# Where the softmax maxima are subtracted: a TensorE matmul into PSUM, or a VectorE subtraction into SBUF ahead of the transposes

**Profile.** How to read it: one execution, slowest core, us unless ns; L and a number is a source line. 1 busy time by engine, 2 the same in 40 slices (tenths; PEclk the granted TensorE clock), 3 DMA queues, 4 the chain that set the end, 5 groups by cost and what they waited for, 6 DMA issues and landing times.

```text
span 1519.2 us, 42229 instructions
## 1 busy us (share of the span) xinstructions
PE 1390.8 (92%) x14552; PEld 1091.2 (72%) x14552; DVE 1156.3 (76%) x2339; ACT 1249.1 (82%) x2290; POOL 1082.9 (71%) x1212
## 2 busy tenths in 40 slices
PE   5756999999999999999999999999999999999984
PEld 3435777777777777777777777777777777777763
DVE  6864777788777877777887778777788777877752
ACT  4654788888888889888888888988888888899873
POOL 2473777777787777777778777777777787777752
PEclk9776999999999999999999999999999999999996
DMA  5311111001000110110001001111111111111100
GB/s 157 117 42 42 26 26 26 21 21 24 21 21 17 24 24 21 24 24 21 21 22 26 21 21 39 38 35 38 35 34 38 34 21 31 38 38 35 38 19 21
DMA packets 158418, 50.91 MB, mean 34 GB/s; under 512 B 122803, under 2 KB 157598, under 8 KB 158366
## 3 DMA queue, kind: packets, MB, share of 16 engines
q1 hardware_dynamic: 149918, 46.03, 12.8%
q10 hardware_dynamic: 8448, 4.20, 0.9%
HBM read 12.46 MB, written 8.39 MB: 14 GB/s over the span
## 4 chain that ended last, share of the span: by engine, by line
PE 31%; ACT 28%; DVE 14%; issue 14%; POOL 4%; DVEq 1%; ACTq 0%; POOLq 0%
ACT L882 5%; DVE ss L978 3%; DVE rot L968 3%; ACT L935 3%; PE p_s L1203 3%; ACT L940 3%; ACT hn L865 2%; ACT sq L790 2%; ACT probs L820 2%; PE p_t L1165 2%; PE p_t L1280 2%; POOL rs L728 2%; ACT v_own L799 2%; PE p_s L1220 2%; PE p_k L1231 2%
## 5 line engine op out<-in xcount | busy, mean ns | idle before, releaser
L702 POOL TENSOR_TENSOR qk_n<-rot 128x1024 f32<-128x1024 f32 x128 | 305.9, 2389 | 43.7 <-DVE rot L968 42.6
L711 POOL TENSOR_TENSOR qk_n<-qk_n,rn 128x1024 f32<-128x1024 f32 x128 | 243.9, 1905 | 12.2
L812 ACT ACTIVATE e<-p_s 128x512 f32<-128x512 f32 x256 | 150.1, 600 | 94.9 <-PE p_s L1212 94.1
L999 DVE TENSOR_REDUCE mx<-p_s 128x4 fp32r<-128x512 f32 x256 | 167.3, 685 | 73.2 <-PE p_s L1203 72.5
L968 DVE TENSOR_TENSOR rot<-p_key,turns 128x1024 f32<-128x1024 f32 x128 | 155.6, 1216 | 11.0 <-ACT sq L790 11.0
L719 POOL TENSOR_TENSOR oT_lo<-oT,oT_hi 128x512 fp32r<-128x512 f32 x128 | 163.7, 1290 | 0.3 <-ACT oT_hi L834 0.3
L978 DVE TENSOR_REDUCE ss<-sq 128x16 f32<-128x1024 f32 x128 | 155.4, 1214 | 7.9 <-ACT sq L790 4.4
L968 DVE TENSOR_TENSOR rot<-p_q,turns 128x1024 f32<-128x1024 f32 x128 | 154.9, 1210 | 6.6 <-ACT sq L790 5.8
L1220 PE MATMUL p_s<-ident,e 128*128 128x128 f32 x1024 | 150.3, 274 | 9.3 <-ACT e L812 9.3
L820 ACT COPY probs<-p_s 128x512 f32<-128x512 f32 x256 | 144.0, 611 | 7.4 <-PE p_s L1220 7.3
L1220 PEld LDWEIGHTS p_s<-ident,e 128*128 128x128 f32 x1024 | 120.9, 140 | 34.4 <-ACT e L812 19.1
(11 more groups left out here) (191 smaller groups left out, 4292.5 us busy)
## 6 DMA issues: line engine op xcount, KB each, us to landing
v_mix<-v_own SPq DMA_DIRECT2D x224, 128.0 KB, 2.6
u<-in_u SPq DMA_DIRECT2D x16, 256.0 KB, 3.0
first_sums<-u ACTq DMA_DIRECT2D x16, 256.0 KB, 2.3
acc<-first_sums SPq DMA_DIRECT2D x16, 256.0 KB, 3.2
out<-acc SPq DMA_DIRECT2D x16, 256.0 KB, 2.7
wqkv_raw<-in_wqkv SPq DMA_DIRECT2D x2, 768.0 KB
w_raw<-in_w SPq DMA_DIRECT2D x2, 341.0 KB
wo_raw<-in_wo SPq DMA_DIRECT2D x2, 256.0 KB
```

The lines of the kernel that those rows point to most:

```text
L702: nc.gpsimd.tensor_tensor(qk_n[:, r % 2].rearrange("p a (h d) -> p a h d", h=2), rot[:, 0].rearrange("p a (h d) -> p a h d", h=2), rot_swa ...
L711: nc.gpsimd.tensor_tensor(qk_n[:, r % 2], qk_n[:, r % 2], rn[:, r % 2].unsqueeze(2).to_broadcast([P, 2 * HEADS, DH]), ALU.mult).then_inc(q ...
L812: nc.scalar.activation(e[g][:, :, :].rearrange("p j c -> p (j c)"), p_s[g][:, :, :].rearrange("p j c -> p (j c)"), ACT.Exp, scale=QK_SCALE ...
L999: nc.vector.tensor_reduce(mx[:, g, :], p_s[g][:, :, :], AX.X, ALU.max).then_inc(max_done[g], 1)
```

**Timings so far.**

| | before |
|---|---|
| median of 3 runs | 1521.5 us |
| profiled execution, its own time | 1521.33 us |
| its span | 1519.2 us |
| TensorE matmul (PE) busy | 1390.8 us, 92%, 14552 instructions |
| TensorE weight load (PEld) busy | 1091.2 us, 72% |
| ScalarE (ACT) busy | 1249.1 us, 82% |
| VectorE (DVE) busy | 1156.3 us, 76% |
| GpSimd (POOL) busy | 1082.9 us, 71% |
| chain that ended last | PE 31%, ACT 28%, DVE 14%, issue 14%, POOL 4% |
| granted TensorE clock, mean | 0.97 |

**Reference program.**

```python
def _layer(x, wqkv, qs, ksc, wo, lg, lb, w1, b1, w2, b2):
    q, k, v = jnp.split(shift_token(x) @ wqkv, 3, axis=-1)      # 8 heads of 64
    q = l2norm(q) * qs
    k = l2norm(k) * ksc
    q, k = rotary_xpos(q, k)
    o = local_attention(q, k, v)
    x = x + o @ wo
    h = layernorm(shift_token(x)) * lg + lb
    a, g = jnp.split(h @ w1 + b1, 2, axis=-1)
    return x + (a * jax.nn.gelu(g, approximate=False)) @ w2 + b2

def local_attention(q, k, v):      # windows of 64, each sees itself and the one before
    sim = jnp.einsum('bhwid,bhwjd->bhwij', bq * 8.0, bk)
    sim = jnp.where(mask, -jnp.finfo(sim.dtype).max, sim)
    attn = jax.nn.softmax(sim, axis=-1)
    return jnp.einsum('bhwij,bhwjd->bhwid', attn, bv)
```

**Patch.** VectorE now subtracts the row maxima from p_s and writes the differences to SBUF (below). TensorE transposes the differences into p_s instead of the exponentials, and the exponential reads the transposed differences and writes probs directly. The matmul with minus_ident, the buffer e and the copy of the transposed exponentials are gone. The copy of the transposed q from p_t to qT goes from VectorE to ScalarE.

```diff
-    mx = sb("mx", [P, 2, PAIRS], F32R)
-    e = [sb(f"e{g}", [P, PAIRS, P]) for g in range(2)]
+    mx = sb("mx", [P, 2, PAIRS])
+    below = [sb(f"below{g}", [P, PAIRS, P]) for g in range(2)]
...
+        def copy_q(b, r):                                   # ScalarE; was tensor_copy on VectorE
+            after_tile(act, q_turned, b, r)
+            after_tile(act, s_done[0], b, r - 1)
+            after_tile(act, s_done[1], b, r - 1)
+            nc.scalar.copy(qT[:, :, :].rearrange("p j c -> p (j c)"), p_t[:, :]).then_inc(qT_ready, 1)
...
         def exp(b, r, g):
-            after_tile(act, sub_done[g], b, r)
-            nc.scalar.activation(e[g][:, :, :].rearrange("p j c -> p (j c)"),
-                                 p_s[g][:, :, :].rearrange("p j c -> p (j c)"), ACT.Exp, scale=QK_SCALE).then_inc(e_ready[g], 1)
-        def copy_probs(b, r, g):
-            after_tile(act, e_turned[g], b, r)
-            after_tile(act, pv_done[g], b, r - 1)
-            nc.scalar.copy(probs[g][:, :, :], p_s[g][:, :, :]).then_inc(p_ready[g], 1)
+            after_tile(act, s_turned[g], b, r)
+            after_tile(act, pv_done[g], b, r - 1)
+            nc.scalar.activation(probs[g][:, :, :].rearrange("p j c -> p (j c)"),
+                                 p_s[g][:, :, :].rearrange("p j c -> p (j c)"), ACT.Exp, scale=QK_SCALE).then_inc(p_ready[g], 1)
...
+        def subtract(b, r, g):                              # VectorE
+            after_tile(dve, max_done[g], b, r)
+            after_tile(dve, s_turned[g], b, r - 1)
+            nc.vector.tensor_tensor(below[g][:, :, :], p_s[g][:, :, :], mx[:, g, :].unsqueeze(2).to_broadcast([P, PAIRS, P]),
+                                    ALU.subtract).then_inc(sub_done[g], 1)
...
-        def subtract_maxima(b, r, g):                       # TensorE
-            after_tile(pe, max_done[g], b, r)
-            nc.tensor.matmul(p_s[g][:, :, :], w["minus_ident"][:, :], mx[:, g, :].unsqueeze(2).to_broadcast([P, PAIRS, P]),
-                             start=False, stop=True, skip_group_check=True).then_inc(sub_done[g], 1)
-        def turn_probs(b, r, g):
-            after_tile(pe, e_ready[g], b, r)
+        def turn_scores(b, r, g):
+            after_tile(pe, sub_done[g], b, r)
             for j in range(PAIRS):
-                last = nc.tensor.transpose(p_s[g][:, j, :], e[g][:, j, :], w["ident"][:, :])
-            last.then_inc(e_turned[g], 1)
+                last = nc.tensor.transpose(p_s[g][:, j, :], below[g][:, j, :], w["ident"][:, :])
+            last.then_inc(s_turned[g], 1)
```

```diff
+            copy_q(s - 1, 3)
+            copy_k(s - 1, 3)
+            exp(s - 1, 2, 1)
+            exp(s - 1, 2, 0)
+            gelu(s - 2, layer, 0)
+            round_o(s - 1, 1)
+            square(s, 2, 1)
+            act.preload_act_table_set(EXP_TABLES)
+            log_norms(s, 1)
+            first_norms(s, 1)
+            gelu(s - 2, layer, 1)
+            round_gated(s - 2, 0)
+            copy_k(s, 0)
+            copy_v(s, 2)
+            round_gated(s - 2, 1)
+            copy_o(s - 1, 2)
+            square(s, 2, 0)
+            gelu(s - 2, layer, 2)
+            act.preload_act_table_set(EXP_TABLES)
+            exp(s - 1, 3, 1)
+            round_gated(s - 2, 2)
```

More of the change, by code:

```diff
@@ L748, in step @@
         def step(s, layer):
-            rest_of_o(s - 2, 1)
+            normalise(s - 1, 1)
             add_turns(s - 1, 2)
@@ L759, in step @@
             normalise(s - 1, 3)
-            rest_of_o(s - 1, 0)
             add_turns(s, 0)
@@ L763, in step @@
             normalise(s, 0)
+            rest_of_o(s - 1, 0)
+            add_turns(s, 1)
             inverse_norms(s, 1)
             rest_of_gated(s - 2, 0)
-            add_turns(s, 1)
-            normalise(s, 1)
+            rest_of_o(s - 1, 1)
             rest_of_gated(s - 2, 1)
@@ L806, in copy_k @@
             nc.scalar.copy(kT[:, :, tile], p_k[:, :].rearrange("p (j c) -> p j c", j=PAIRS)).then_inc(kT_ready, 1)
+        def copy_q(b, r):
+            if not there(b):
+                return
+            after_tile(act, q_turned, b, r)
+            after_tile(act, s_done[0], b, r - 1)
+            after_tile(act, s_done[1], b, r - 1)
+            nc.scalar.copy(qT[:, :, :].rearrange("p j c -> p (j c)"), p_t[:, :]).then_inc(qT_ready, 1)
         def exp(b, r, g):
@@ L893, in step @@
         def step(s, layer):
-            round_o(s - 2, 1)
-            square(s - 1, 2, 0)
-            act.preload_act_table_set(EXP_TABLES)
+            exp(s - 2, 3, 0)
+            copy_q(s - 1, 0)
+            round_o(s - 2, 2)
+            copy_v(s - 1, 3)
+            square(s - 1, 3, 1)
+            copy_o(s - 2, 3)
+            log_norms(s - 1, 2)
+            round_o(s - 2, 3)
             exp(s - 1, 0, 0)
+            first_norms(s - 1, 2)
             exp(s - 1, 0, 1)
             copy_k(s - 1, 1)
-            round_o(s - 2, 2)
@@ L917, in step @@
-            square(s, 0, 0)
+            copy_q(s - 1, 1)
+            square(s - 1, 3, 0)
+            split_rounded(s, layer)
+            copy_h2(s - 2)
+            copy_o(s - 1, 0)
+            square(s, 0, 0)
+            square(s, 0, 1)
+            log_norms(s - 1, 3)
+            exp(s - 1, 1, 1)
             first_norms(s - 1, 3)
             copy_k(s - 1, 2)
-            copy_o(s - 1, 0)
-            square(s, 0, 1)
-            round_o(s - 1, 0)
-            layernorm(s - 2)
-            copy_v(s, 0)
+            exp(s - 1, 1, 0)
@@ L925, in step @@
+            layernorm(s - 2)
+            copy_q(s - 1, 2)
+            copy_v(s, 0)
+            log_norms(s, 0)
+            round_hn(s - 2)
+            square(s, 1, 1)
+            first_norms(s, 0)
+            round_o(s - 1, 0)
+            copy_o(s - 1, 1)
+            copy_v(s, 1)
+            square(s, 1, 0)
+            copy_q(s - 1, 3)
+            copy_k(s - 1, 3)
             exp(s - 1, 2, 1)
-            round_hn(s - 2)
             exp(s - 1, 2, 0)
-            copy_v(s, 1)
             gelu(s - 2, layer, 0)
-            square(s, 1, 1)
@@ L1079, in step @@
         def step(s, layer):
+            rotate(s - 1, 3, layer, 1)
+            weighed_mean(s - 1, 0, 0)
+            rotate(s - 1, 3, layer, 0)
+            weighed_mean(s - 1, 0, 1)
+            sum_squares(s - 1, 3)
+            add_to_x(s - 2, layer)
+            maxima(s - 1, 1, 1)
+            maxima(s - 1, 1, 0)
+            subtract(s - 1, 1, 1)
+            statistics(s - 2)
             clip(s - 1, 3)
[L1081 to L1084, removed]
             variances(s - 2)
+            subtract(s - 1, 1, 0)
+            rotate(s, 0, layer, 1)
             rotate(s, 0, layer, 0)
[L1087 to L1091, removed]
             sum_squares(s, 0)
             clip(s, 0)
-            copy_q(s - 1, 3)
+            weighed_mean(s - 1, 1, 1)
             weighed_mean(s - 1, 1, 0)
+            rest_of_hn(s - 2)
+            maxima(s - 1, 2, 1)
+            subtract(s - 1, 2, 1)
+            maxima(s - 1, 2, 0)
+            subtract(s - 1, 2, 0)
+            rotate(s, 1, layer, 1)
+            rotate(s, 1, layer, 0)
             sum_squares(s, 1)
-            rotate(s, 1, layer, 0)
+            weighed_mean(s - 1, 2, 1)
             clip(s, 1)
-            weighed_mean(s - 1, 2, 1)
-            maxima(s - 1, 3, 1)
             weighed_mean(s - 1, 2, 0)
@@ L1103, in step @@
             maxima(s - 1, 3, 0)
-            rotate(s, 1, layer, 1)
             gated_values(s - 2, layer, 1)
-            copy_q(s, 0)
+            maxima(s - 1, 3, 1)
+            subtract(s - 1, 3, 0)
+            subtract(s - 1, 3, 1)
+            rotate(s, 2, layer, 1)
+            gated_values(s - 2, layer, 2)
+            sum_squares(s, 2)
+            rotate(s, 2, layer, 0)
             weighed_mean(s - 1, 3, 1)
             weighed_mean(s - 1, 3, 0)
-            gated_values(s - 2, layer, 2)
+            clip(s, 2)
             maxima(s, 0, 0)
             maxima(s, 0, 1)
-            rotate(s, 2, layer, 1)
-            rotate(s, 2, layer, 0)
-            copy_q(s, 1)
+            subtract(s, 0, 0)
+            subtract(s, 0, 1)
             add_ffn(s - 2, layer)
-            sum_squares(s, 2)
-            clip(s, 2)
             add_result(s - 2, layer)
[L1119 to L1124, removed]
         nc.vector.memset(kT[:, :, 0:WIN], 0.0).then_inc(zeroed, 1)
@@ L1302, in step @@
         def step(s, layer):
-            after_step(pe, ffn_done, s - 3)
+            after_tile(pe, oT_ready, s - 2, 3)
             if isinstance(s, int):
[L1305 to L1319, removed]
+                after_tile(pe, qT_ready, s - 1, 0)
+            turn_q(s - 1, 1)
             after_tile(pe, o_ready[0], s - 2, 3)
@@ L1325, in step @@
             weigh(s - 1, 0, 0)
+            if layer_of(s - 3, layer) == 1:
+                after_second(pe, result_ready, s - 3)
+            after_tile(pe, rot_done[0], s - 1, 2)
+            project_q(s - 1, 3, layer)
+            after_step(pe, ffn_done, s - 3)
```

(141 more changed lines are left out.)

56 lines of the change are left out of this document (5 added, 51 removed).

**Predicted.** The prediction took the pipelined steps, and in them TensorE, as the bound: 1521 us less 58 (1.8 us x 32 steps) for the matmuls and less 13 (0.4 us a step) for shorter chains gives 1450 us, range 1400 to 1505.

**Effect.** Run time went down by 1.5%.

| | before | after |
|---|---|---|
| median | 1522.74 us (4 runs) | 1498.97 us (4 runs, 1496.34 to 1500.99) |
| ratio to before | | 0.9848, 95% interval 0.9819 to 0.9878 |
| span of the profiled execution | 1519.2 us | 1495.4 us |

The kernel is 1.5% faster, 24 us. The predicted time was 1450 us, 4.7% less than before.

The account below looks back on a forecast made before the run.

Parts of the forecast that it names:

- The step of the prediction that failed: In each full step TensorE stays the fullest engine: 38.8 us busy plus 1.5 us idle, 40.3 us, 58 us less in all.
- What TensorE saves: In each step TensorE loses eight matmuls of 128x512 at 0.22 us, 1.8 us a step.
- The estimates for the new operations: Per step: eight subtractions on VectorE at 690 ns, 5.5 us; four copies of q on ScalarE at about 0.6 us, 2.4 us.
- A second step: Exponential's hop leaves each tile's chain and ScalarE's stretch around the gelus loses two loads: 0.4 us a step, 13 us.
- The other half of the term: Between scores and weights one ScalarE pass stands instead of two; part of the 0.4 us a step, not sized alone.
- The rival that was named: VectorE, 86% busy, delays transposes behind queued rotations: 2.8 us a step of new TensorE waits, 1553 us; slower: chance 0.10.

**Why the prediction was right in direction and wrong in size.**

**The direction was right, the size was not.** 1450 us was forecast with a range of 1400 to 1505, and 1498.97 came: inside, near the slow end, with 24 us of the 71 that were promised.

**The main cause: in the new order of the hand-written lists of operations TensorE runs out of its own work sooner than ScalarE gives a bank of PSUM back (the memory that matmuls write to), so its one long wait grew from 0.8 to 1.8 us a step.** The step of the prediction that failed carried the idle time of before over as if it belonged to TensorE: "at 38.8 us with its 1.5 us of idle time: 40.3 us a step by it alone". By the list of waits 1.4 us of it were spent waiting for other engines, 0.8 of them in one place. There, once a step, TensorE needs the bank p_v for the next values, and the second gelu has yet to read it. In whole steps TensorE's idle time rose from 1.5 to 2.2 us in both layers, about 23 us in 32 steps.

The traces show how the wait grew. From the filling of the bank to the end of the gelu it was 4.9 us before and 2.9 after, but of other work for TensorE in that time there were 4.1 us before and 1.1 after: matmuls that stood behind the filling stand ahead of it in the new list. This is read from the two traces; no kernel was run with TensorE's list alone put back there.

What makes the bank come back so late is shown by runs. Between the first and the second gelu ScalarE loads the exp tables for the norms of one tile and then gelu's tables again, 2.6 us for the two loads. With these norms put behind the third gelu, so that both loads fall away, the kernel took 1435.9 us, 63 less than the changed one; with only the two loads put back into that kernel, it took 1486.6. Two further loads a step added to the changed kernel where ScalarE is idle changed nothing, 1499.5 us. So the place counts, not the number. The same two loads stand between the first two gelus in the kernel before too: they limit both kernels, and the new order made them dearer.

Another place is not free either. With the norms put between the second and the third gelu, still with four loads a step, the kernel took 1533.9 us, 35 more than the changed one: the wait for the second gelu was gone, but TensorE stood for 1.2 us for a copy and for 1.1 us for the third gelu, both behind the moved loads.

**What TensorE saves was right.** Eight matmuls at 0.22 us were put at 1.8 us a step, and its busy time in layer 0 fell by 1.8 us. In layer 1 it fell by 0.7, with the stretches at half clock in it. The estimates for the new operations held too: 682 ns for the subtraction against 690, 585 ns for the copy of q against 0.6 us.

**A second step failed: the 0.4 us a step, 13 us in all, put on ScalarE's shorter chain.** The argument "the ScalarE stretch around the gelus loses two loads that lay on the chain" took a shorter stretch for a shorter wait. From the start of the first gelu to that of the third it did shrink, from 14.8 us (1000.71 to 1015.50 us before) to 8.5 (1022.97 to 1031.46 after). The wait grew all the same, since what TensorE had to do in that time shrank more. The other half of the term, one pass of ScalarE instead of two between scores and weights, was not tried alone. The Trainium skill, "ScalarE: Activation LUTs", section "Table sets: the hidden batching unit", advises to batch calls by table set and not by function. This case's runs agree, with one bound: all three gelus together save 63 us, but two loads more in idle time cost nothing.

**The rival that was named, VectorE standing in TensorE's way, was worth little in the new lists and most of the waits in the old ones.** With half of the subtraction taken off VectorE (2.1 us a step; the kernel leaves out that part of the computation) the kernel took 1488.5 us, 10.5 less. But with the new operations in the old lists, the copy of q left on VectorE and all six table loads kept, it took 1597.2 us, 4.9% slower than before, and three of TensorE's four longest waits were for VectorE. The prediction's 1.8 us a step for the matmuls is the same in both, and they lie 98 us apart; how much of that is the order, the copy of q or the two table loads was not tried.

**A term was missing: the clock in layer 1.** The prediction took the full clock for granted, as in the steps before. After the wait of 1.8 us the granted clock fell to 0.50, 1.2 GHz, for 3.4 us in every third step of layer 1, and such a step took 43.1 us instead of 41.6; with one more fall between the layers, five times some 1.5 us make 7 to 8 us. In the kernel with the norms behind the third gelu, which has no such wait, the clock stayed full through the full steps of both layers. The three misses, 23, 13 and 7 to 8 us, add up to about 44 of the 47 us that were forecast and did not come.

**Busy time is not the time that a matmul holds up.** The prediction used the busy share of TensorE as its measure of how full it is. The Trainium skill, "Trainium Kernel Development and Optimization", section "Performance Expectations", warns that matmul busy time is a bad metric for how close a kernel is to roofline, because matmuls are pipelined. The trace agrees on the pipelining: a matmul of 512 columns is busy for 0.39 us and the next starts 0.23 us after it, so records overlap and can hide a short gap.

**What to carry to other kernels.**

When operations leave the fullest engine, look first at each wait that it has in a step and ask who ends it, and how much work of its own the engine has until then: here the gelu came 2.0 us sooner, the work until then was 3.0 us less, and the wait grew by 1.0 us. Put changes of ScalarE's tables where ScalarE is idle, and not between two functions that hand one PSUM bank back to TensorE; which load counts is seen from TensorE's waits, not from ScalarE's total. And price a rewrite of the lists apart from the operations: here the new operations were 4.9% slower than before in the old lists, and 1.5% faster in the new ones, which also moved the copy of q to ScalarE and saved two table loads.

**What the runs showed of the hardware that was not expected.**

- A wait of under 2 us was followed by half clock: in layer 1 of the changed kernel the granted clock fell to 0.50 in every third step, some 1.1 to 1.2 us after the end of a wait of 1.8 us. In layer 0 the same wait came in every step and the clock stayed full. That is no property of the layer: with half of the subtraction left out, the same wait was followed by half clock in three steps of layer 0 and in one of layer 1. With the norms between the second and the third gelu, where the two waits were 1.2 and 1.1 us, the clock fell in seven steps; with one wait of 1.3 us a step, and with the new operations in the old lists, where the longest wait was 1.4 us, it stayed full through the steps of both layers. What tells the steps with a fall from those without was not tried.
- A table load costs ScalarE little beyond its own record. In the changed kernel, from 1024.68 to 1025.97 us, the load's 1.28 us begins 0.02 us after the end of the operation ahead of it, and the next operation starts 0.01 us after the load. "ScalarE: Activation LUTs" of the Trainium skill, section "What ACT_TABLE_LOAD costs", adds a drain of about 1.38 us to the load's 1.28; no such time shows here beside the load, and the measurement decides: two loads put back into the kernel that had the norms behind the third gelu cost 51 us in 32 steps, 1.6 us a step, less than their own 2.6, since in that kernel ScalarE waited 0.9 us for TensorE at this place.
